# Attention over 3,125 nodes: units of four source blocks in place of two, and one buffer of scores in place of two

**Trace summary.** One profiled execution on the slowest core, in us unless ns is written; L12 is line 12 of the kernel. 1 busy time (PEld: TensorE's weight loads), 2 busy tenths in 40 slices (PEclk: granted clock), 3 DMA queues, 4 the chain that ended last, 5 costly groups with the idle time before them and its releaser, 6 DMA issues. The chain is left out here.

```text
span 4992.7 us, 99660 instructions
## 1 busy us (share of the span) xinstructions
PE 3556.1 (71%) x30232; PEld 2709.8 (54%) x30233; DVE 3435.8 (69%) x8289; ACT 1357.4 (27%) x2732; POOL 1039.5 (21%) x1062
## 2 busy tenths in 40 slices
PE   4777767761544444343448999979999799989997
PEld 2333367751444443333335555545555489977996
DVE  7898857666566665665645777737777677767776
ACT  2444434010111111111114655635565500011000
POOL 0000000004777777666640000000000000000000
PEclk8999979865555555555558999979999789988998
DMA  2333345622222222221111211111112121112110
GB/s 56 118 98 118 98 159 190 242 93 73 64 63 61 61 67 61 56 63 55 48 38 61 78 66 66 59 48 66 66 66 74 42 70 53 46 37 83 46 53 26
DMA packets 234391, 372.84 MB, mean 75 GB/s; under 512 B 167983, under 2 KB 177317, under 8 KB 234198
## 3 DMA queue, kind: packets, MB, share of 16 engines
q1 hardware_dynamic: 196438, 266.57, 16.5%
q0 software_dynamic: 34160, 83.88, 6.0%
q10 hardware_dynamic: 3600, 20.48, 1.0%
HBM read 270.92 MB, written 99.93 MB: 74 GB/s over the span
## 5 line engine op out<-in xcount | busy, mean ns | idle before, releaser
L1178 POOL DMA_INDIRECT en_got<-edge_q,en_now x928 | 938.6, 1011 | 412.0 <-issue 264.2
L1385 PE MATMUL en_t<-ident,en_got 128*128 128x128 f32 x928 | 256.8, 432 | 830.2 <-DVE en_got L1277 830.1
L1385 PEld LDWEIGHTS en_t<-ident,en_got 128*128 128x128 f32 x928 | 169.9, 221 | 881.0 <-DVE en_got L1277 880.8
L467 PE MATMUL cnt_ps<-cnt_hot_l,cnt_hot_k 128*128 128x400 bf16 x1600 | 339.6, 352 | 145.7 <-DVE cnt_hot_l L430 126.3
L1978 PE MATMUL r0s_ps<-hp,r0s_bits 128*128 128x194 bf16 x5000 | 418.6, 247 | 10.4 <-DVE r0s_bits L1938 10.4
L1978 PEld LDWEIGHTS r0s_ps<-hp,r0s_bits 128*128 128x128 f16 x5000 | 418.1, 98 | 10.8 <-issue 10.5
L1978 PE MATMUL r1s_ps<-hp,r1s_bits 128*128 128x192 bf16 x5000 | 414.5, 246 | 10.5 <-DVE r1s_bits L1938 10.5
L1437 ACT ACTIVATE en_hid<-en_t 128x512 f32<-128x512 f32 x232 | 138.5, 597 | 1039.2 <-PE en_t L1385 1022.8
L1978 PEld LDWEIGHTS r1s_ps<-hp,r1s_bits 128*128 128x128 f16 x5000 | 414.1, 97 | 10.8 <-issue 10.6
L1393 PEld LDWEIGHTS en_o<-en_w2s,en_hid 128*128 128x128 f32 x1856 | 413.5, 331 | 0.0
L1393 PE MATMUL en_o<-en_w2s,en_hid 128*128 128x64 f32 x1856 | 409.6, 408 | 0.0
(11 more groups left out here) (416 smaller groups left out, 6272.1 us busy)
## 6 DMA issues: line engine op xcount, KB each, us to landing
count_panels<-cnt_panel SPq DMA_DIRECT2D x25, 800.0 KB, 3.4
type_panels<-cnt_panel SPq DMA_DIRECT2D x25, 800.0 KB, 5.1
source_rows<-cnt_panel SPq DMA_DIRECT2D x25, 800.0 KB, 8.2
c0s_panel<-count_panels SPq DMA_DIRECT2D x25, 800.0 KB, 4.3
count_rows<-c0s_rows ACTq DMA_DIRECT2D x25, 800.0 KB, 3.4
c1s_panel<-count_panels SPq DMA_DIRECT2D x25, 800.0 KB, 5.5
c1s_rows<-count_rows SPq DMA_DIRECT2D x25, 800.0 KB, 7.3
a0s_no_row<-count_rows SPq DMA_DIRECT2D x25, 800.0 KB, 5.9
```

The lines of the kernel that those rows point to most:

```text
L467: last = pe.matmul(ps[u][:, c * CUT:c * CUT + LO], halves[:, c, :], lows, start=fresh, stop=True, skip_group_check=True)
L1178: pool.indirect_dma_start(out=got[:, i, j, :], out_offset=None, in_=k.q[:, :], in_offset=bass.IndirectOffsetOnAxis(ap=now[i][:, j:j + 1], ...
L1385: last = pe.transpose(tps[i % 2][:, j * P:(j + 1) * P], got[:, i, j, :], k.ident[:, :])
```

**Starting point.**

| what | us |
|---|---|
| the profiled execution, its own time | 4994.4 |
| its span | 4992.7 |
| TensorE, VectorE, ScalarE busy in the span | 3556.1, 3435.8, 1357.4 |
| first layer of attention, about 2664 to 3271 us; in the stretch 2950 to 2974: TensorE, VectorE, ScalarE busy of 24.00 | 22.02, 17.96, 14.62 |
| the same stretch, granted TensorE clock | 1.00 |
| one copy of a unit from PSUM (128x512, L1623, 300 in a layer) | 0.593 |
| one transpose of 128x128 (L1675, 1250 in a layer), from start to modelled end | 0.287 |

**Task.**

```python
def _transformer_conv(x, src, dst, wq, bq, wk, bk, wv, bv, ws, bs):
    n = x.shape[0]
    q = (x @ wq + bq).reshape(n, H, C)
    k = (x @ wk + bk).reshape(n, H, C)
    v = (x @ wv + bv).reshape(n, H, C)
    qi = q[dst]
    kj = k[src]
    vj = v[src]
    alpha = jnp.einsum('ehc,ehc->eh', qi, kj) / jnp.sqrt(jnp.asarray(C, x.dtype))
    amax = jax.ops.segment_max(alpha, dst, num_segments=n)
    ...
    ex = jnp.exp(alpha - amax[dst])
    denom = jax.ops.segment_sum(ex, dst, num_segments=n)
    a = ex / (denom[dst] + 1e-16)
    out = jax.ops.segment_sum(a[:, :, None] * vj, dst, num_segments=n)
    out = out.mean(axis=1)
    return out + x @ ws + bs
```

**Patch.** A unit is four blocks of 128 source nodes instead of two, so a window has 7 units instead of 13, and the four chunks of the exponentials and the weighting hold 8, 8, 4 and 5 blocks instead of 6, 8, 6 and 5. The transposes of a unit fill two PSUM banks of 512, for which room is made: there is one pair of score banks (one for each head) instead of two pairs, both sums share a bank, and `turn_back` writes a bank of its own. A score may therefore start only when the slice before it has been masked. The order of TensorE changes with it: one score ahead of the first unit instead of two, then one behind each of units 0 to 3 and two behind unit 4. The order of VectorE's steps is the same.

```diff
-        UNIT = [(b, min(2, W - b)) for b in range(0, W, 2)]
+        BLOCKS = 4
+        UNIT = [(b, min(BLOCKS, W - b)) for b in range(0, W, BLOCKS)]
         NU = len(UNIT)
-        CHUNK = [(0, 3), (3, 7), (7, 10), (10, NU)]
+        CHUNK = [(0, 2), (2, 4), (4, 5), (5, NU)]
         NC = len(CHUNK)
         chunk_of = [c for c, (a, b) in enumerate(CHUNK) for _ in range(a, b)]
 
-        def slot(j):
-
-            return j % 2 if j < CHUNK[0][1] else (j + 1) % 2
-
-        def slot_before(j):
-
-            return 1 if j == CHUNK[0][1] + 1 else j - 1 if j == CHUNK[0][1] else j - 2
...
-        ext = [sb(f"ext{u}", [P, 4 * P], F32) for u in range(2)]
+        ext = [sb(f"ext{u}", [P, 2 * BLOCKS * P], F32) for u in range(2)]
         out_t = sb("out_t", [P, P], F32)
-        sps = [[ctx.enter_context(nc.psum_tensor(f"{name}_s{u}{h}", [P, CUT], F32)) for h in range(2)]
-               for u in range(2)]
-        tps = [ctx.enter_context(nc.psum_tensor(f"{name}_t{u}", [P, CUT], F32)) for u in range(2)]
-        ops = [ctx.enter_context(nc.psum_tensor(f"{name}_o{u}", [P, CUT], F32)) for u in range(2)]
+        sps = [ctx.enter_context(nc.psum_tensor(f"{name}_s{h}", [P, CUT], F32)) for h in range(2)]
+        tps = [ctx.enter_context(nc.psum_tensor(f"{name}_t{u}", [P, 2 * CUT], F32)) for u in range(2)]
+        back = ctx.enter_context(nc.psum_tensor(f"{name}_b", [P, CUT], F32))
+        outs = ctx.enter_context(nc.psum_tensor(f"{name}_o", [P, CUT], F32))
+        ops = [outs[:, u * P:(u + 1) * P] for u in range(2)]
...
-                sp.wait_ge(veiled, (w - 1) * NS + 2)
+                sp.wait_ge(veiled, (w - 1) * NS + 1)
...
-                act.activation(ext[(u + j) % 2][:, 0:2 * n * P], tps[slot(j)][:, 0:2 * n * P],
+                act.activation(ext[(u + j) % 2][:, 0:2 * n * P], tps[(u + j) % 2][:, 0:2 * n * P],
...
-            pe.sem_inc(veiled, 2)
+            pe.sem_inc(veiled, 1)
...
-                    last = pe.matmul(sps[(u + i) % 2][h][:, 0:wd], qw[u][h * D:(h + 1) * D, :],
+                    last = pe.matmul(sps[h][:, 0:wd], qw[u][h * D:(h + 1) * D, :],
...
-                if j == CHUNK[0][1] + 1:
-                    wait_alone(pe, done, w + 1, passed_e)
-                wait_alone(pe, lined, w * NU + slot_before(j) + 3, passed_e)
+                wait_alone(pe, lined, w * NU + j + 1, passed_e)
                 wait_alone(pe, weighed, w * NC + chunk_of[j] + 1, passed_e)
                 for i in range(n):
                     for h in range(2):
-                        last = pe.transpose(tps[slot(j)][:, (2 * i + h) * P:(2 * i + h + 1) * P],
+                        last = pe.transpose(tps[(u + j) % 2][:, (2 * i + h) * P:(2 * i + h + 1) * P],
...
-                wait_alone(pe, lined, (w + 1) * NU + 1 + 3, passed_e)
-                pe.transpose(tps[1][:, 0:P], out_t[:, :], k.ident[:, :]).then_inc(backed, 1)
+                wait_alone(pe, done, w + 1, passed_e)
+                pe.transpose(back[:, 0:P], out_t[:, :], k.ident[:, :]).then_inc(backed, 1)
...
-            NEXT = {0: 2, 1: 3, 3: 4, 5: 5, 7: 6}
+            NEXT = {0: (1,), 1: (2,), 2: (3,), 3: (4,), 4: (5, 6)}
...
-                    score(w + 1, 1 - u, 1)
...
-                    if more and j in NEXT:
-                        score(w + 1, 1 - u, NEXT[j])
+                    for i in NEXT.get(j, ()) if more else ():
+                        score(w + 1, 1 - u, i)
...
-                    last = v.tensor_tensor_reduce(seen[u][:, h, c:c + wd], sps[(u + i) % 2][h][:, 0:wd],
+                    last = v.tensor_tensor_reduce(seen[u][:, h, c:c + wd], sps[h][:, 0:wd],
...
-                    own.did(v.scalar_tensor_tensor(z, tps[1][:, h * D:(h + 1) * D], total[:, h:h + 1], z,
+                    own.did(v.scalar_tensor_tensor(z, back[:, h * D:(h + 1) * D], total[:, h:h + 1], z,
```

More of the change, by code:

```diff
@@ L1628, in take_out @@
                 act.wait_ge(backed, w + 1)
-                act.activation(out_t[:, :], ops[u][:, 0:P], ACT.Copy).then_inc(outed, 1)
+                act.activation(out_t[:, :], ops[u], ACT.Copy).then_inc(outed, 1)
             def window(w, u, following):
@@ L1685, in sum_up @@
                     for h in range(2):
-                        last = pe.matmul(ops[u][h * D:(h + 1) * D, 0:P], k.va[:, b + i, h * D:(h + 1) * D],
+                        last = pe.matmul(ops[u][h * D:(h + 1) * D, :], k.va[:, b + i, h * D:(h + 1) * D],
                                          ext[(u + j) % 2][:, (2 * i + h) * P:(2 * i + h + 1) * P],
@@ L1716, in _ @@
             wait_alone(pe, outed, W + 2, passed_e)
-            pe.transpose(tps[1][:, 0:P], out_t[:, :], k.ident[:, :]).then_inc(backed, 1)
+            wait_alone(pe, done, W, passed_e)
+            pe.transpose(back[:, 0:P], out_t[:, :], k.ident[:, :]).then_inc(backed, 1)
         @block.vector
@@ L1737, in find_top @@
             def find_top(w, u):
-                wait_alone(v, veiled, (w + 1) * NS + 2, passed_v)
+                wait_alone(v, veiled, (w + 1) * NS + 1, passed_v)
                 own.do(v.tensor_reduce(top[:, :], most[u][:, :, :], AX.X, ALU.max))
```

**Effect.** The edit cost 2.9% of the run time.

The changed kernel takes 5136.5 us (median of two runs, 5130.6 and 5142.39) against 4991.48 before: 1.0288 times as long, with a 95% interval of 1.027 to 1.0306. The profiled execution took 5142.39 us, with a span of 5140.7.

What follows compares the result with a forecast made beforehand. TensorE, busy 22.02 of 24.00 us, was taken to bound the pass. Waits of 5.7 us instead of some 2, less 2.0 us saved, gave 25.4 us a pass: 50 x 1.35 = 67, 4991 + 67 = 5058 us, range 5005 to 5110.

Steps and rivals of the forecast that it cites:

- What bounds the pass: In each attention pass before the change, TensorE, busy 22.02 of 24.00 us, is the limit, with one stall of 1.59 us.
- Larger units save 2.0 us of switches a pass: On TensorE, 12 fewer batches a pass, each saving 0.17 us of idle weight loader between transposes and products: 2.0 us.
- One buffer makes score and mask a loop of 2.76 us: Between TensorE and masking: 1.33 us from score to mask, then 1.43 us until the next score may start.
- The walk through one pass: One pass in the new order with the old durations: 5.7 us of TensorE waits, less 2.0 us, giving 25.4 us.
- some 2.9 us of waiting at the seam: TensorE waits about 2.9 us since score 6, mask, maximum and exponentials run in series ahead of the last products.
- multiplied a pass by 50: 25 passes in each of two layers, each 1.35 us longer: 50 x 1.35 = 67 us for the kernel.
- strongest way to the other side: Masks and weighting overlap the single buffer better, waits stay, switches come off in full: 4891 us; faster by over 2%: 0.04.

Runs made afterwards that it cites:

- later exponentials: Changed kernel with the exponentials of the next pass's first chunk behind the copy of unit 5, ahead of that of unit 6: 5076.61 us, ratio 1.0168.

**Why the prediction was wrong.**

The prediction was 5058 us, 1.3% slower, with a range up to 5110; the change measured 5136.5, 2.9% slower. The direction was right, the size was less than half.

The main cause of the outcome is the single score buffer. Put alone into the kernel before, with units of two kept and the scores put in an order that fits it, it measured 1.0285 times the time before, while the whole change measured 1.0288. With the second buffer given back to the kernel with units of four and later exponentials (at the price of one of the two transpose buffers), the time fell by 165 us, from 5076.6 to 4911.7 us. That the two ratios agree so closely is chance. With the single buffer alone a pass (one window of 128 target nodes, 50 in the two layers) averages 26.4 us, all at full clock; with units of four, the passes of the changed kernel that lose nothing to the clock take 25.44, and the clock brings the average back up to 26.49.

- **What bounds the pass.** The prediction held that TensorE, busy 22.02 of 24.00 us before, would change from the bound into an engine that waits. That was right: over 500 us in mid layer its busy time fell from 455.7 to 408.1 us, and the waits that grew are those along the chain of score, mask, score, maximum, exponentials, copy and products.
- **Larger units save 2.0 us of switches a pass.** Right in mechanism and near in size. From transposes to products the weight loader still idles 0.17 us each time, and there are fewer times. With two score buffers and the later exponentials in both, units of four in place of two took 84.5 us off (4996.2 to 4911.7), 1.7 us a pass. With the single buffer they were worth about 1.0 us a pass (26.4 to 25.44). The Trainium skill, "TensorEngine Tiling (Array Packing)", section "Key Properties", says that changing the tiling mode drains TensorE. The traces agree with it: 0.17 us at each change between full-array transposes and products on 64 columns, and none between full-array transposes and the full-array matmuls that one experiment put behind them.
- **One buffer makes score and mask a loop of 2.76 us.** Right in size for the passes: 2.79 us from score 0 to score 1 with the single buffer alone (the prediction took 1.43 us from a mask to the next score where its own rows give 1.46). The walk through one pass gave 25.4 us; nine of the 44 measured passes of the changed kernel took 25.43 to 25.45, and so did most passes of the kernel with matmuls added in the wait. The walk had four waits of TensorE: before score 1, for the weighted exponentials of the second chunk, before score 6, and at the seam, where the last products wait for the copy behind the next pass's exponentials. It put them at 0.7, 0.4, 1.7 and 2.9 us; the trace has 0.64, 0.57, 1.66 and 2.42. The pass before was put at 24.04 us from a single one; the average is 23.92.
- **The step that failed: all durations were taken at full clock.** The prediction itself foresaw some 2.9 us of waiting at the seam, and took the first products, the first score and the first transposes behind it at the durations of before. In the changed kernel TensorE waits 2.42 us there, the granted clock falls to 0.50 (1.2 GHz), the first score takes 2.08 us instead of 1.13, and the products ahead of it 0.4 us more. In that pass it made 1.4 us, the distance from 25.4 to the 26.8 us measured, and in the kernel with the added matmuls the slow passes are longer than the others by the same 1.4 us. Over all passes the average is 26.49 us, 1.05 us more than the passes that lose nothing to the clock. It doesn't cost time at every seam: in the first layer 5 of 22 first scores took 1.13 us, at three of them because the low clock came ahead of the wait and was hidden in it. With matmuls whose result nothing reads put into the wait, the kernel took 5115.0 us, 1.0235 times the time before instead of 1.0288, or 26 us less, although it does more, and its clock still fell in some passes (0.98 to 0.99 on average). In the kernel before, the wait of 1.59 us at the same place left the clock at 1.00 in nearly every pass; one pass of 25.26 us in the first layer, with 0.50 behind that same wait, is the exception. The Trainium skill, "TensorE: Matmul & The Clock Gate", section "HAM oscillation — how this bites in real kernels", describes a loop that waits for a DMA in each turn, so that the next burst starts cold. The trace agrees with it in most passes, with 0.50 behind the wait, though here the wait is for ScalarE.
- **A term that was left out: the preparation of the first pass.** The prediction multiplied a pass by 50 and forgot that each layer starts with seven scores and nothing between them. There the loop can't be hidden, and TensorE runs at 0.50, so a score comes every 3.73 us instead of the 2.79 at full clock: 35.5 us instead of 23.2, which is 24.6 us in the two layers. It could be read from the code, where the seven scores stand in a row.
- **The sum, mended.** The layers grew by 145.5 us. The two preparations are 24.6 us. The clock is 48 x 1.05 = 50 us, of which the added matmuls took back 33 by the extent of the layers (1371.4 less 1338.1). Passes at full clock are 48 x 1.52 = 73 us (25.44 less 23.92), for which the prediction had 67. These add up to 148; the 2 to 3 us too many stay open.

The prediction's strongest way to the other side, that the waits stay as they were and the switches come off in full (4891 us), did not happen in this change, but its time is near that of the kernel with two score buffers, units of four and the exponentials one copy later: 4911.7 us.

**What to carry to other kernels.**

When a buffer is given up to pay for larger units elsewhere, count first what the second buffer hid: a producer and a consumer that alternate on one buffer need the sum of both durations for each item, and wherever nothing else stands between them (the preparation ahead of a loop, two items in a row) all of it shows. When a forecast leaves TensorE idle for longer at one place than before, read the granted clock around the waits that are there, and take the durations behind the new wait also at 1.2 GHz; the range should reach to that case. If PSUM has to be found, try whose second buffer is cheapest: here that of the transposes cost little and that of the scores a great deal.

**What the runs showed of the hardware.**

- With one wait of 1.59 us a pass the granted clock of TensorE stayed at 1.00 in nearly every pass; with one of 2.42 us, and others of 1.66 and less, it fell to 0.50 for a time in most. In the changed kernel the low clock costs 1.4 us in the pass shown, where it lies behind the wait, and nothing where it lies ahead of it and the wait takes it up. Work whose result nothing reads, put in that wait, made a kernel faster by 26 us.
- An fp32 matmul is two instructions in the profile. On all 128 rows each instruction took 0.33 us for 384 columns (14 in 4.68 us), while the four instructions of 512 columns of a score took 1.13 us together. The two heads' scores lie on separate halves of the rows and so seem to have run side by side. That fits the Trainium skill, "TensorEngine Tiling (Array Packing)", section "Key Properties", by which different tiles can work in parallel. No run here took the heads apart.
- A copy of two PSUM banks at once (128x1024 fp32) took 1.02 us on ScalarE, against 2 x 0.593 us for two copies of 512.
